# Second unit's mixer input turned on TensorE among the first unit's first 256 tokens

**Trace summary.** How to read it: one execution, slowest core, us unless ns; L and a number is a source line. 1 busy time by engine, 2 the same in 40 slices (tenths; PEclk the granted TensorE clock), 3 DMA queues, 4 the chain that set the end, 5 groups by cost and what they waited for, 6 DMA issues and landing times.

```text
span 2174.9 us, 31201 instructions; the slowest of 8 cores (2165.2 to 2174.9 us)
## 1 busy us (share of the span) xinstructions
PE 2089.5 (96%) x10156; PEld 1004.1 (46%) x10156; DVE 1252.8 (58%) x2036; ACT 824.2 (38%) x1049; POOL 376.7 (17%) x776
## 2 busy tenths in 40 slices
PE   5678889999999999999999999999999999999998
PEld 4566434444444444444444444444444444444443
DVE  7756684664747475564748566474747556373403
ACT  6887415143342505234251514324250423424230
POOL 0110212121221212121121212122121212111100
PEclk8899999999999999999999999999999999999999
DMA  9578514333332424333231433433242433422110
GB/s 295 181 202 236 156 55 149 78 122 96 112 98 68 145 59 146 73 121 102 106 113 39 155 78 113 106 112 98 64 147 61 145 73 121 102 92 69 50 58 39
DMA packets 184431, 241.20 MB, mean 111 GB/s; under 512 B 133032, under 2 KB 133198, under 8 KB 184016
## 3 DMA queue, kind: packets, MB, share of 16 engines
q1 hardware_dynamic: 184272, 239.21, 36.0%
HBM read 169.96 MB, written 37.75 MB: 96 GB/s over the span
## 4 chain that ended last, share of the span: by engine, by line
PE 89%; DVE 4%; issue 2%; ACT 2%; DMA 2%; SPq 1%; POOL 0%; DVEq 0%; ACTq 0%; POOLq 0%
PE pb L638 38%; PE pc L689 37%; PE pc L615 5%; PE pb L597 4%; PE pt L550 2%; PE pc L786 1%; DVE raw L1104 1%; PE pb L653 1%; PE pb L671 1%; DVE raw L1106 1%; SPq L287 0%; PE pc L597 0%; DMA wst<-w 0%; DVE xs L1243 0%; DMA n1fm<-n1tm 0%
## 5 line engine op out<-in xcount | busy, mean ns | idle before, releaser
L689 PE MATMUL pc<-w2r,gel 128*128 128x512 fp8e4 x4032 | 882.1, 379 | 1.6 <-DVE pool L1235 1.6
L638 PE MATMUL pb<-n2fm,w1r 128*128 128x512 bf16 x3840 | 843.5, 380 | 6.3 <-ACT gel L919 5.7
L689 PEld LDWEIGHTS pc<-w2r,gel 128*128 128x128 bf16 x4032 | 394.4, 98 | 478.0 <-issue 2.7
L638 PEld LDWEIGHTS pb<-n2fm,w1r 128*128 128x128 fp8e4 x3840 | 375.7, 98 | 462.6 <-issue 13.8
L919 ACT ACTIVATE gel<-pb,b1col,a1col 128x512 bf16<-128x512 f32 x480 | 371.3, 774 | 448.8 <-PE pb L638 448.1
L874 ACT ACTIVATE pool<-pool,rsn 128x1024 f32<-128x1024 f32 x127 | 157.0, 1236 | 788.9 <-POOL rsn L455 788.9
L450 POOL TENSOR_SCALAR te<-mv 128x1 f32<-128x1 f32 x256 | 99.8, 390 | 1699.9 <-DVE mv L1110 1524.2
L1256 DVE TENSOR_TENSOR pool<-pc,a2rep 128x1024 f32<-128x1024 f32 x63 | 77.0, 1222 | 389.0 <-PE pc L689 388.6
L453 POOL TENSOR_TENSOR rsn<-te,mhalf 128x1 f32<-128x1 f32 x256 | 169.7, 663 | 38.6 <-POOL te L450 1.2
L1235 DVE TENSOR_TENSOR pool<-pc,n1tm 128x1024 f32<-128x1024 f32 x64 | 78.3, 1224 | 147.6 <-PE pc L615 147.1
L1243 DVE TENSOR_TENSOR xs<-xs,pool 128x1024 f32<-128x1024 f32 x64 | 78.4, 1225 | 109.9 <-ACT pool L874 107.1
(11 more groups left out here) (158 smaller groups left out, 1284.9 us busy)
## 6 DMA issues: line engine op xcount, KB each, us to landing
w1r<-scr_w SPq DMA_DIRECT2D x128, 512.0 KB, 3.6
xs<-x SPq DMA_DIRECT2D x64, 512.0 KB, 5.9
out<-xs SPq DMA_DIRECT2D x63, 512.0 KB, 2.9
xl<-x SPq DMA_DIRECT2D x60, 512.0 KB, 5.8
gel<-w SPq DMA_DIRECT2D x16, 512.0 KB, 15.4
w2r<-w SPq DMA_DIRECT2D x16, 512.0 KB, 7.2
wst<-w SPq DMA_DIRECT2D x15, 512.0 KB, 8.8
xs<-w SPq DMA_DIRECT2D x11, 512.0 KB, 8.4
```

The source lines that it names most:

```text
L638: mm = e.matmul(pb[hb % 2][:, :], w[:, k * 512 + hbq * 128:k * 512 + (hbq + 1) * 128], n2fm[:, k * T:(k + 1) * T], start=(k == 0), stop=(k ...
L689: mm = e.matmul(pcm[m % 2][:, ng * 512:(ng + 1) * 512], gel[:, hb * T + m * 128:hb * T + (m + 1) * 128], w2r[:, hb * H + ng * 512:hb * H + ...
```

**Old kernel.**

| what | value |
|---|---|
| time, median of 3 runs | 2175.42 us (2175.0 to 2176.6) |
| the profiled execution, its own time | 2176.51 us |
| its span on the slowest core, core 7 | 2174.9 us (cores 2165.2 to 2174.9) |
| TensorE (PE) busy | 2089.5 us, 96% |
| VectorE (DVE) busy | 1252.8 us, 58% |
| ScalarE (ACT) busy | 824.2 us, 38% |
| GpSimd (POOL) busy | 376.7 us, 17% |
| chain that ended last | PE 89%, DVE 4%, issue 2%, ACT 2%, DMA 2% |

**Task.**

```python
n1 = layernorm(x)
Bu = einsum('blh,pht->blpt', n1, B_mat)          # P = 256 oscillators, 2 parts
ys = associative_scan(M, F(Bu))                   # damped 2x2 rotation along the sequence
mixed = einsum('blpt,hpt->blht', ys, C_mat)       # part 0 minus part 1
x = x + layernorm(mixed + n1 * D_vec)
bw1 = mean(abs(w1), 1) * sign(w1)                 # w1: 4096 x 1024
bw2 = mean(abs(w2), 1) * sign(w2)                 # w2: 1024 x 4096
h = gelu(layernorm(x) @ bw1.T + b1)
x = x + layernorm(h @ bw2.T + b2)
```

**Patch.** The second unit's mixer input is turned on TensorE (`t1(1, i)`, among the first half's groups) and evacuated by VectorE (`n1fm_in`); its four DMA transposes are gone. Its statistics, its loads of x and its norms are placed earlier, all within the first half. B of the second unit is issued at groups 1 to 6 of the second half instead of 8 to 13, C at 20 to 26 instead of 27 to 31. The first unit's second mixer and feed-forward norms stand two to three groups earlier on ScalarE. VectorE's absolute sums are spread anew among the scan's parts. The semaphore counts of the later DMA turns follow.

```diff
@@ -283,7 +283,7 @@
 
                 e.wait_ge(act_done, A_["ap", 1, w, i])
                 if i == 0:
-                    e.wait_ge(pe_done, E_["bu", w - 1, 3] if w >= 2 else E_["bu", 0, 1, 3])
+                    e.wait_ge(pe_done, E_["bu", w - 1, 3])
                 e.dma_start(out=n1fm.ap().rearrange("q (k j) -> q k j", k=8)[:, :, i * 128:(i + 1) * 128],
                             in_=n1tm[:, i * H:(i + 1) * H], transpose=True).then_inc(d_t1, 16)
 
@@ -335,6 +335,8 @@
             for j in range(28, 32):
                 load_w(j)
             keep_w1(5)
+            load_xl(1, 2)
+            load_xl(1, 3)
             for j in range(32, 35):
                 load_w(j)
             load_w(35)
@@ -345,17 +347,10 @@
             load_w1(1)
             load_w1(2)
             load_w(37)
-            turn1(1, 0)
-            turn1(1, 1)
-            load_xl(1, 2)
-            load_xl(1, 3)
             for j in range(38, 46):
                 load_w(j)
             load_w1(3)
-            load_w(46)
-            turn1(1, 2)
-            turn1(1, 3)
-            for j in range(47, 52):
+            for j in range(46, 52):
                 load_w(j)
             load_w1(4)
             for j in range(52, 55):
@@ -472,13 +467,13 @@
             ln(2, 0, 0)
             ln(2, 0, 1)
             ln(1, 1, 0)
+            ln(1, 1, 1)
             ln(3, 0, 2)
             ln(3, 0, 3)
+            ln(1, 1, 2)
+            ln(1, 1, 3)
             ln(2, 0, 2)
             ln(2, 0, 3)
-            ln(1, 1, 1)
-            ln(1, 1, 2)
-            ln(1, 1, 3)
             ln(3, 1, 0)
             ln(3, 1, 1)
             ln(2, 1, 0)
@@ -583,8 +578,10 @@
                 E_.did("bu", 0, h, b)
 
             def b_group(v, b):
-                if b == 0:
-                    e.wait_ge(d_t1, 64 * v)
+                if b == 0 and v == 1:
+                    e.wait_ge(dve_done, V_["evac", "t1", 1, 3])
+                elif b == 0:
+                    e.wait_ge(d_t1, 64 * (v - 1))
                 if b >= 2:
                     e.wait_ge(dve_done, V_["u", v, b - 2])
                 elif v == 1:
@@ -752,16 +749,20 @@
                     b_half(1, hb - 5)
                 if hb in (13, 14):
                     c_tile(0, hb - 11)
-                if hb in (26, 27):
-                    t3(0, hb - 24)
+                if hb in (18, 19):
+                    t1(1, hb - 18)
+                if hb in (23, 24):
+                    t3(0, hb - 21)
+                if hb in (28, 30):
+                    t1(1, (28, 30).index(hb) + 2)
             for hb in range(32):
                 ffn1b(hb)
                 if hb % 8 != 7:
                     pump(1)
-                if hb in (8, 9, 11, 13):
-                    b_group(1, (8, 9, 11, 13).index(hb))
-                if hb in (27, 28, 30, 31):
-                    c_tile(1, (27, 28, 30, 31).index(hb))
+                if hb in (1, 2, 4, 6):
+                    b_group(1, (1, 2, 4, 6).index(hb))
+                if hb in (20, 21, 25, 26):
+                    c_tile(1, (20, 21, 25, 26).index(hb))
             for m in range(4):
                 for hb in range(32):
                     ffn2(0, m, hb)
@@ -961,22 +962,20 @@
                     pump(1)
                 if hb < 2:
                     t1_out(0, 2 + hb)
-                if hb in (18, 19):
-                    mixed(0, hb - 16)
-                if hb in (23, 24):
-                    n2(0, hb - 21)
-                if hb in (26, 28):
-                    n1(1, (26, 28).index(hb))
+                if hb in (8, 9):
+                    n1(1, hb - 8)
+                if hb in (16, 17):
+                    mixed(0, hb - 14)
+                if hb in (20, 21):
+                    n2(0, hb - 18)
+                if hb in (25, 27):
+                    n1(1, (25, 27).index(hb) + 2)
             for hb in range(32):
                 gelu_half(1, hb)
                 if hb % 8 != 7:
                     pump(1)
-                if hb in (1, 2):
-                    n1(1, 1 + hb)
-                if hb == 29:
-                    mixed(1, 0)
-                if hb == 31:
-                    mixed(1, 1)
+                if hb in (22, 24):
+                    mixed(1, (22, 24).index(hb))
             if NU > 1:
                 mixed(1, 2)
                 mixed(1, 3)
@@ -1121,14 +1120,17 @@
                     e.wait_ge(d_xl[k % 2], 16 * (k // 2 - 1))
                     stats(1, v, i, xl[k % 2])
 
+            def n1fm_in(v, i):
+                evac(n1fm.ap().rearrange("q (k j) -> q k j", k=8)[:, :, i * 128:(i + 1) * 128], "t1", v, i)
+
             def n2fm_in(v, m):
                 evac(n2fm.ap().rearrange("q (k j) -> q k j", k=8)[:, :, m * 128:(m + 1) * 128], "t3", v, m)
 
             def dterm(v, i):
-                if v == 0:
-                    e.wait_ge(pe_done, E_["t1", 0, i])
+                if v < 2:
+                    e.wait_ge(pe_done, E_["t1", v, i])
                 elif i == 0:
-                    e.wait_ge(d_t1, 64 * v)
+                    e.wait_ge(d_t1, 64 * (v - 1))
                 e.tensor_tensor(n1tm[:, i * H:(i + 1) * H], drep[:, :], n1tm[:, i * H:(i + 1) * H], M).then_inc(dve_done, 1)
                 V_.did("dt", v, i)
 
@@ -1426,6 +1428,8 @@
             weigh(1)
             V_.at["weighed",] = V_.n
 
+            stats1(1, 0)
+            stats1(1, 1)
             dterm(0, 2)
             dterm(0, 3)
             after(V_.n)
@@ -1434,43 +1438,45 @@
                 tail_half(1, b)
             carry(0)
             wabs(24, 26)
-            stats1(1, 0)
             mix(0, 2)
             mix(0, 3)
+            stats1(1, 2)
+            stats1(1, 3)
+            n1fm_in(1, 0)
+            n1fm_in(1, 1)
             x1(0, 2)
             x1(0, 3)
-            stats1(1, 1)
             n2fm_in(0, 2)
             n2fm_in(0, 3)
-
-            stats1(1, 2)
-            stats1(1, 3)
-            wabs(36, 38)
+            n1fm_in(1, 2)
+            n1fm_in(1, 3)
             for i in range(4):
                 dterm(1, i)
-            wabs(40, 42)
+
+            wabs(36)
             umul(1, 0)
-            wabs(44)
             umul(1, 1)
+            wabs(38)
             tail(1, 0)
-            wabs(46)
+            wabs(40)
             umul(1, 2)
             tail(1, 1)
-            wabs(48)
+            wabs(42)
             umul(1, 3)
             tail(1, 2)
-            wabs(50)
+            wabs(44, 46)
             tail(1, 3)
-            wabs(52)
+            wabs(48)
             carry(1)
-            wabs(54, 56, 58)
+            wabs(50, 52)
             mix(1, 0)
-            wabs(60)
+            wabs(54)
             mix(1, 1)
-            wabs(62)
+            wabs(56)
             x1(1, 0)
             mix(1, 2)
             mix(1, 3)
+            wabs(58, 60, 62)
 
             e.wait_ge(act_done, A_["wabs", 63])
             a2v = a2acc.ap().rearrange("q (d c) -> q d c", c=4)
```

**Effect.** The edit hardly moved the run time (-0.24%).

The changed kernel takes 2170.83 us (median), the kernel before 2176.38 us in the same runs: a ratio of 0.9976, 95% interval 0.9967 to 0.9986. It is faster by 5.6 us, less than half of the 12 us that were forecast. The profiled execution has a span of 2169.3 us on its slowest core, core 5.

The account below looks back on a forecast made before the run. TensorE was taken as the bound of the later units, held before them by w2 tiles and the second unit's mixer input; -8.3 - 4 - 2 - 1.7 - 2 + 2 + 2.5 + 1.5 = -12 us gave 2163 us, range 2153 to 2172.

Parts of the forecast that it names:

- the price of the DMA turns: Before the steady units: TensorE's 6.6 us wait for two late DMA turns and the slower B group behind it go, about 8.3 us.
- the last wait for a weight tile: End of the w2 tile stream: 4 us of the 5.3 us wait go, plus 2 us for the clock behind it.
- the gain in the second projection: Second projection's stretch: C being earlier lets DVE begin it earlier, 2 us gained.
- The second half: Half with the w2 tiles: gains from DMA turns, last weight-tile wait, clock and earlier C, forecast 16 us shorter.
- 1.7 counted: Ahead of the second projection: C being earlier takes away the 1.65 us there, entered as 1.7 us gained.
- The first half: Costs of 2 us for four TensorE turns, 2.5 us for two more ScalarE norms, 1.5 us for waits at advanced norms.
- waits at the advanced norms: First half: the second norms move three groups forward and may be waited for, 1.5 us lost.
- the way to a slower end that the prediction named: First half: nearly full ScalarE stands at advanced norms for queued DVE additions, about 15 us, giving 2181 us; slower, chance 0.05.
- the later units pass a gain on: Later units: bound by TensorE, so the gain made before them arrives at the end, giving 2163 us.

**Why the prediction was wrong.**

The direction was right, the size was not: 12 us were forecast, 5.6 us measured (6.0 us at equal clock, that is, with all cores granted 0.984 or more). The stage times below are medians of four cores of one execution each; the first and second half are the two times 256 tokens of the first unit's first projection.

**The main cause of the gain** is that the second unit's mixer input is no longer turned by DMA in the midst of the load stream. With the turns moved to TensorE and nothing else changed, the half in which the w2 tiles come in fell from 91.4 to 82.6 us, 8.9 us before rounding, at an unchanged first half (73.4 us), and the kernel took 2169.3 us at equal clock, against 2176.5 before and 2170.5 with the whole change. All the other parts of the change, the earlier norms, loads, B and C and the new order of the sums, leave the two halves together where the turns alone put them: 156.0 us with the turns alone (73.4 + 82.6), 156.3 us with everything (79.4 + 76.9), 164.9 us before.

**The main cause of the shortfall** is one of those parts, the place of one VectorE sum. With that sum moved ahead of two additions the two halves take 149.9 us (79.4 + 70.5), and the whole 2164.1 us at equal clock: the other parts would have given 5 to 6 us more than the turns alone, and this one operation took them.

**Right: the price of the DMA turns.** 8.3 us were read from a wait of 6.6 us and the slower B group behind it. 8.9 us were measured in the half, and 7.2 us at the end at equal clock. That they lie so close is partly luck: 8.3 us is a reading of the slowest core, while the wait was 3.6 to 5.7 us on the four cores compared, and waits for weight tiles fell with it. The Trainium skill (VectorE: DVE Perf Modes, "The three transpose paths") gives 390 ns on TensorE and 1309 ns by DMA for one 128x128 block, and under "Rules for kernel authors" it advises TensorE where PSUM will do as the destination. The trace agrees in the order, not in the figures: eight such blocks take 0.61 us on TensorE, and a DMA turn of eight took 3.9 us in the median from issue to landing before the change and up to 14.7 us among the weight loads.

**Failed: the last wait for a weight tile.** The prediction counted 4 us of its 5.3 us and 2 us of clock behind it as gained, because B and the scan come earlier and the sums were "brought forward". The wait that it had read was for tile 60, whose buffer the sum of tile 56 freed late, and that wait did go, on all eight cores. But not every sum was brought forward. Only four buffers serve the last eight tiles; tile 62 goes into the buffer of tile 58, and the new order puts the sum of tile 58 behind all four mixed additions, where it had stood ahead of the first. So a new wait of 4.8 to 7.1 us, for tile 62, took the place of the old one, and this term gained nothing. With that one sum ahead of the third and fourth additions the wait fell from 6.52 to 0.19 us (on one core traced in both), the half by 6.4 us, and the kernel took 2164.3 us, ratio 0.9939 (0.9916 to 0.9963). So the 6 us were about the right size; what was wrong is that this order of the sums gives them. This is the largest step that failed, and the place of the sum can be read from the diff.

**Failed: the gain in the second projection.** 2 us were forecast there since VectorE would be ahead when it starts. VectorE was ahead, and then waited 4.2 us for the third unit's x (core 1): its loads stand in the SP queue behind a w1 load that waits for the last group of the first projection. Before, the last tile of C followed that group, and the first of these loads was issued 2.4 us ahead of the second projection; now the second projection follows at once, and the load is issued 1.9 us after its start. The stage grew by 0.7 us, and on two of the eight cores TensorE waited 2.3 and 3.9 us for the third unit's turn. With those two loads put ahead of the w1 loads that wait went away, the stage was 2.6 us shorter than in the changed kernel, and the time at equal clock fell from 2170.5 to 2168.1 us. The later wait for ScalarE, 5.4 us, was not moved by this: it ends 48.3 us after the start of B with these loads earlier and 48.4 us without. That VectorE's scans of the third unit, between B and the output that is waited for, set this distance is likely, but was not tried.

**Right in the sum, wrong in the parts: the second half and the first.** The second half was forecast 16 us shorter and was 14.6 us shorter, but 6 us of the forecast (the last tile's) did not come, and 4.6 us came that were not counted: some 2.6 us by the norms and loads that left the half, 1.4 us by B, C and the sums (3.1 us by putting them back, 1.7 counted) and 0.6 us by the turns. These three are no larger than the differences between cores; that they nearly made up for the missing 6 us is luck. The first half was forecast 6 us longer and was 6.0 us longer. 1.5 us of that were forecast for waits at the advanced norms; with these norms and their turns put back by two to three groups the half fell from 79.4 to 76.0 us, 3.4 us, of which some 1.2 us can be the spread of this half between executions (the same code took 78.2 us in another kernel). ScalarE works in its written order, and stood 1.2 us for the norm's statistics while TensorE waited 3.2 us for the activations behind it.

So the way to a slower end that the prediction named, ScalarE standing at the advanced norms, was real, with 2 to 3 us and not 15. It was right, too, that the later units pass a gain on: the rest of the span is 1847.1 to 1847.9 us in all seven kernels. (In the page before, TensorE is under 90% busy in the first six of 40 slices, up to some 326 us, and in the last one, not in the first seven.) The four cores compared gained 7.3 us in the median; the time of the whole, set by the slowest of eight, 5.6 us. Of the difference the traces show only that the half with the load stream varies between cores (84.3 to 92.5 us before and 75.1 to 79.8 after among these four); why it does was not tried.

**What to carry to other kernels.**

A turn by DMA in the midst of a load stream costs its wait and the loads held behind it, so here it was worth 0.6 us of TensorE for each 128 tokens, although TensorE is the bound. When a reordering is to shorten a wait for a buffer, follow every buffer of the ring: which operation frees it, and where this one operation stands in the new order; a wait of the same size in the new profile can be another one. A stage that ends earlier gains only if the loads of the next one do not hang on its last step. Here work moved forward on ScalarE, which works in its written order, was paid for twice: for itself, and for all that stood behind its waits.

**What the runs showed that was not expected.**

- One VectorE sum of 1.2 us, moved by two additions, was worth 6.4 us in its half and 6.4 us at the end against the changed kernel (2164.1 against 2170.5 us at equal clock).
- Moving the whole preparation of a unit forward, apart from its turns, changed the two halves together by 0.3 us, though it moved 5 to 6 us from one into the other; with the one sum moved it gains 6 us.
- After the 6.7 us wait TensorE runs at the lower of its two clock levels, 1.2 GHz: 1.94 us for eight transposes that take 1.04 us otherwise, in a window with a granted clock of 0.83 (220 to 240 us, core 5). That belongs to the price of such a wait, but not of every one: behind the 2.33 us wait ahead of the third unit's B (core 1) the group takes its usual 1.89 us.
